# Relative-position products written in runs of seven, half-width warm-up matmuls, and four moves of the order in layer 1 of a two-layer attention kernel

## The chip, the cores and the metric

One Trainium2 chip, all 8 cores. Each core computes two of the sixteen images and none talks to another. The metric is the device time in microseconds of the slowest core; a time in a profile is taken from the first instruction of that core.

## The reference

Two residual attention layers on 16 images of 14 x 14 tokens and 192 channels, 12 heads of 16:

```python
x = x + layer0(group_norm(x))        # 32 groups
x = x + layer1(group_norm(x))

# layer 0: low-rank additions to the q and v weights
qkv = x @ qkv_w.T + qkv_b; q += x @ la_q.T @ lb_q.T; v += x @ la_v.T @ lb_v.T
# layer 1: each of q, k, v goes through a depthwise 3x3 convolution and a layer norm over the 16 of a head
q, k, v = (layer_norm(dwconv3x3(t)) for t in (q, k, v))
# both layers
attn  = q * scale @ k.T + rel_h[q, kh] + rel_w[q, kw]   # relative positions by row (axis 0) and column (axis 1)
out   = softmax(attn) @ v            # layer 1 adds q to out before the projection
return out @ proj_w.T + proj_b
```

## The kernel before

Every engine has its own program, written out in order; semaphores tie them together. TensorE (PE) does all products, ScalarE (ACT) copies out of PSUM, rounds and exponentiates, VectorE (DVE) reduces, normalises and takes differences, GpSimd (POOL) does side work, and SyncE (SP) issues the copies, one after the other. PSUM is shared by three small pools: `bank_a` (two tiles), `bank_b` (two double tiles) and `bank_c`. A tile of a pool may be written again when the engine that reads its last use has counted a semaphore; `a_wait_free(use)` waits for all earlier uses of that tile, in the order of the list `USES_A`.

**Precision.** q, k and the relative products are each split into a high part (rounded by ACT) and a low part (what is left, by DVE or POOL). SP copies high and low parts of q and k and of the two axes' products (`rel`) into the rows of `q_aug` and `k_aug`, ten copies for each image and layer, so that one product gives the whole score. `aug_loaded[i]` counts their landing.

**Relative products** (`relative(layer, axis)`): 14 products for each axis into a tile of `bank_b`, in two halves k. ACT writes the high half (L1073), DVE the low half (L853), both from PSUM into `rel`. For axis 0 a PSUM run of 14 goes to 14 neighbours in `rel`; for axis 1 the same run of 14 goes to elements that lie 14 apart.

**Attention** (`attention(layer)`, in the order of `attention_steps(layer)`): "first" is the scores of the first four heads (L543, two groups of four products into `bank_b`, reduced by DVE L881), "scores" a later head (L534, reduced by L874), "max" turns the maxima to a row (L561), which ACT writes into `q_aug` (L1086); "scoresT" makes the transposed scores (L571), ACT takes their exponential (L1114), "values" multiplies by v (L590), ACT copies out (L1106), DVE and POOL divide by the sums (L892 to L899, L1249), "project" multiplies by the output weights (L620 in layer 0, L646 in layer 1). "residual" (layer 1, L632 to L636) is what the result gets besides attention: x, the bias and q's projection, for image 0 ahead of the attention, for image 1 between the first scores; ACT saves it (`save_ahead`, L1093) and DVE adds it at the end (L949).

**Warm-ups** (`keep_warm`, L492): products of zeros in PE's program at the places of the table `WARM`, each 128 x 512 (128 x 196 ahead of the first "max"). The one at "aug" starts when the tile of the layer's first use of `bank_a` is free.

**Layer 1 ahead of its attention**: for q, k and v in turn a projection (L709), a convolution (L727), sums, centring, squares and the root (DVE L957, L963, L974, ACT L1176, L1145, L1148), and for q and k a scaling (DVE L979), a transposition on PE (L740) and a write-out (L988, L995). DVE's program there ends with: `variance(1)`, `relative(1, 0)`, `scale(1)`, `relative(1, 1)`, `channels_k`, `channel_sums(2)`, `centre(2)`; ACT's with `square(2)`, `save_ahead(0)`.

## Time and profile before

| | us |
|---|---|
| median of 2 runs (117.41 to 117.47) | 117.44 |
| the profiled execution, its own time | 116.83 |
| its span on the slowest core (core 5) | 114.8 |
| spans of the 8 cores | 113.1 to 114.8 |
| busy on core 5: PE, DVE, ACT, POOL | 105.4, 75.1, 56.3, 22.4 |
| the chain that ended last, by engine | PE 67%, DVE 17%, ACT 5%, nothing shown 5% |

The profile shows one execution, on its slowest core unless another is named. Its own time is 2.0 us more than the span, for what lies around the program. PE's busy time contains the warm-ups (two groups of wide ones with 7.3 and 7.1 us in the list of groups), so its 92% is no measure of the work that it has. PEclk is the clock granted to TensorE: 1.00 is 2.4 GHz, 0.50 is 1.2 GHz.

### The profile page before, as it was taken

The numbers are of one execution on the slowest core, as the hardware profiler recorded it, in microseconds if no ns is written. First come the engines' busy times: TensorE is split into PE (matmuls) and PEld (weight loads), VectorE is DVE, ScalarE is ACT, GpSimd is POOL, SyncE is SP. The second block draws the span as 40 slices with busy tenths as digits, with TensorE's granted clock in tenths as the row PEclk, the third lists the DMA queues.
The fourth block names the chain that finished last, engine by engine and source line by source line (L and its number), as shares of the span: only waits on it lengthen the run. The fifth ranks groups of instructions, "written<-read, shape, count | busy, mean of one in ns | idle before, by whom it ended". The sixth has DMA issues, their size and how long they took to land.

```text
span 114.8 us, 2384 instructions; the slowest of 8 cores (113.1 to 114.8 us)
## 1 busy us (share of the span) xinstructions
PE 105.4 (92%) x911; PEld 83.3 (73%) x916; DVE 75.1 (65%) x196; ACT 56.3 (49%) x96; POOL 22.4 (20%) x33
## 2 busy tenths in 40 slices
PE   5998999997789999989999999999999899999890
PEld 2664447993567887768589998898969678878580
DVE  5877144660868699469750367889956686994660
ACT  0435838441076888930313052584340778888600
POOL 8990033000000022240000000420016240222310
PEclk9997699999999999999999999999999999999999
DMA  2895004546854988201000000084566300000003
GB/s 69 168 197 175 0 0 121 157 138 188 220 157 85 290 283 282 72 16 18 0 0 6 0 0 0 3 234 127 157 191 182 108 0 6 3 0 6 0 12 93
DMA packets 7050, 10.80 MB, mean 94 GB/s; under 512 B 847, under 2 KB 6209, under 8 KB 7040
## 3 DMA queue, kind: packets, MB, share of 16 engines
q1 hardware_dynamic: 7040, 10.66, 33.1%
q8 instruction: 7, 0.11, 0.4%
q14 instruction: 3, 0.02, 0.1%
HBM read 4.56 MB, written 0.30 MB: 42 GB/s over the span
## 4 chain that ended last, share of the span: by engine, by line
PE 67%; DVE 17%; issue 5%; ACT 5%; DMA 1%; POOL 1%; DVEq 0%
PE bank_b L522 9%; PE bank_a L492 6%; PE bank_b L571 5%; DVE neg_max L874 5%; PE bank_a L709 5%; PE bank_a L598 5%; PE bank_b L727 5%; PE bank_b L492 4%; PE bank_c L590 4%; PE bank_a L534 3%; PE bank_c L727 2%; PE bank_c L709 2%; ACT q_aug L1086 2%; DVE sums_t L892 2%; PE bank_a L646 2%
## 5 line engine op out<-in xcount | busy, mean ns | idle before, releaser
L1114 ACT ACTIVATE probs<-bank_b 98x784 f32<-98x784 f32 x24 | 19.0, 808 | 2.6 <-PE bank_b L571 2.3
L874 DVE TENSOR_REDUCE neg_max<-bank_a 98x2 f32<-98x392 f32 x28 | 15.2, 558 | 4.6 <-PE bank_a L534 4.5
L571 PE MATMUL bank_b<-q_aug,k_aug 128*98 128x196 f32 x96 | 13.4, 264 | 1.3 <-ACT q_aug L1086 0.9
L1249 POOL TENSOR_TENSOR attn<-attn,sums 128x196 f32<-128x196 f32 x10 | 6.0, 600 | 43.2 <-DVE sums L899 40.6
L571 PEld LDWEIGHTS bank_b<-q_aug,k_aug 128*98 128x98 f32 x96 | 10.6, 163 | 2.7 <-ACT q_aug L1086 1.7
L590 PE MATMUL bank_c<-probs,v_aug 128*32 128x196 f32 x192 | 11.3, 334 | 1.0 <-ACT probs L1114 1.0
L522 PEld LDWEIGHTS bank_b<-full,rel_w 96*84 96x84 f32 x112 | 9.8, 162 | 0.7 <-issue 0.7
L522 PE MATMUL bank_b<-full,rel_w 96*84 96x56 f32 x112 | 10.1, 257 | 0.1
L534 PE MATMUL bank_a<-k_aug,q_aug 128*98 128x196 f32 x56 | 9.8, 267 | 0.1
L492 PE MATMUL bank_b<-idle 128*128 128x512 bf16 x21 | 7.3, 474 | 1.2 <-DVE idle L1002 1.2
L492 PE MATMUL bank_a<-idle 128*128 128x512 bf16 x23 | 7.1, 443 | 1.5 <-DMA q_aug<-rel 0.8
L534 PEld LDWEIGHTS bank_a<-k_aug,q_aug 128*98 128x98 f32 x56 | 6.9, 163 | 2.0 <-issue 1.4
L1086 ACT ACTIVATE q_aug<-bank_c 4x784 fp32r<-4x784 f32 x6 | 4.9, 814 | 7.1 <-PE bank_c L561 7.1
L590 PEld LDWEIGHTS bank_c<-probs,v_aug 128*32 128x32 f32 x192 | 6.4, 109 | 2.4 <-ACT probs L1114 1.7
L892 DVE STREAM_TRANSPOSE sums_t<-attn 128x224 f32<-128x224 f32 x12 | 4.9, 405 | 4.7 <-POOL attn L1249 4.5
L881 DVE TENSOR_REDUCE neg_max<-bank_b 98x4 f32<-98x784 f32 x4 | 3.7, 971 | 5.4 <-PE bank_b L543 5.4
L1073 ACT ACTIVATE rel<-bank_b 84x392 fp32r<-84x392 f32 x8 | 5.3, 668 | 3.1 <-PE bank_b L522 3.1
L874 DVE TENSOR_REDUCE neg_max<-bank_c 98x2 f32<-98x392 f32 x12 | 6.7, 556 | 0.1
L1274 POOL TENSOR_TENSOR low<-full,high 96x392 fp32r<-96x392 f32 x2 | 2.0, 1021 | 22.0 <-ACT high L1223 22.0
L853 DVE TENSOR_TENSOR rel<-bank_b,rel 84x392 fp32r<-84x392 f32 x8 | 5.4, 691 | 1.4 <-ACT rel L1073 1.4
L709 PE MATMUL bank_a<-w_qkv,xn_pad 97*126 97x192 f32 (+1 forms) x32 | 5.9, 330 | 0.2 <-DVE xn_pad L843 0.2
L957 DVE TENSOR_REDUCE ln_sum<-bank_b 98x48 f32<-98x768 f32 x2 | 1.9, 954 | 6.1 <-PE bank_b L727 6.1
(128 smaller groups left out, 200.0 us busy)
## 6 DMA issues: line engine op xcount, KB each, us to landing
conv_w<-in_conv_taps SPq DMA_DIRECT2D x3, 771.8 KB
q_aug<-rel SPq DMA_DIRECT2D x16, 128.6 KB
q_aug<-high SPq DMA_DIRECT2D x8, 147.0 KB
k_aug<-high SPq DMA_DIRECT2D x8, 147.0 KB
q_aug<-low SPq DMA_DIRECT2D x4, 147.0 KB
k_aug<-low SPq DMA_DIRECT2D x4, 147.0 KB
w_o<-in_w_o SPq DMA_DIRECT2D x2, 288.0 KB
w_qkv<-in_w_qkv SPq DMA_DIRECT2D x1, 432.0 KB
```

What stands on the lines that cost most here:

```text
L492: mm(tile[:], idle[:, 0:128], idle[:, 0:tile.shape[-1]], start=True, stop=True)
L522: ins = mm(tile_b(use)[0:REL_ROWS, k, n * IC * W:(n + 1) * IC * W], rel_w[:, 2 * layer + axis, H - 1 - at:2 * H - 1 - at, :], src, start=T ...
L534: ins = mm(tile_a(use)[0:HALF, z * T:(z + 1) * T], q_aug[:, n // 2, i, n % 2, z * HALF:(z + 1) * HALF], k_aug[:, n // 2, i, n % 2, :], sta ...
L571: ins = mm(tile_b(use)[0:HALF, m, z * T:(z + 1) * T], k_aug[:, p, i, m, z * HALF:(z + 1) * HALF], q_aug[:, p, i, m, :], start=True, stop=True)
L590: ins = mm(tile_c(quad)[32 * j:32 * j + 32], v_aug[:, z, i, 4 * q + j, :], probs[:, (2 * quad + j // 2) % PROBS, j % 2, z, :], start=(z == ...
L709: ins = mm(dst[0:HALO, z * C:(z + 1) * C], xn_pad[0:rows, i, k, z * HALF:z * HALF + HALO], w_qkv1[0:rows, k, t * C:(t + 1) * C], start=(k ...
L727: ins = mm(conv_tile(t)[0:HALF, b, n * ZN:(n + 1) * ZN], conv_w[:, m], conv_in[:, :, m].rearrange("p z i h -> p z (i h)"), start=True, sto ...
L874: v.tensor_reduce(neg_max[:, i, n // 4, :, n % 4], tile_a(use)[0:HALF, 0:2 * T].rearrange("p (z t) -> p z t", z=2), AX_X, ALU.max, negate= ...
L892: v.transpose(sums_t[:].rearrange("p b r -> p (b r)"), attn[:, i, q]).then_inc(sums_taken, 1)
L1086: s.activation(q_aug[0:2 * FP, f * FP:(f + 1) * FP, i], tile_a(use)[0:2 * FP, 0:T].unsqueeze(1).unsqueeze(1).to_broadcast([2 * FP, FP, 2, T]),
L1114: s.activation(probs[0:HALF, pair % PROBS].rearrange("p m z t -> p m (z t)"), tile_b(use)[0:HALF, :, 0:2 * T], ACT.Exp).then_inc(b_done_of ...
L1249: v.tensor_tensor(attn[:, i, q, 0:T], attn[:, i, q, 0:T], sums[:, q, 0:T], ALU.mult).then_inc(attn_ready, 1)
```

## The change

- `keep_warm` issues products of 128 x 256, and `WARM` counts these: most places have twice the number, which is the same work. Others differ: "low rank" 2 to 8, ("mean", 0, 0) 2 to 2, ("ln", 1) 4 to 2, ("aug", 1) 5 to 4, ("max", 1) 3 to 0, and a new place "weights" (6) between the group norm's variance and the wait for layer 0's weights. The zeros are half as many.
- `rel_views`: for axis 1 both engines go through the elements in another order, so that `rel` is written in runs of 7 neighbours and PSUM is read 56 elements apart.
- DVE, layer 1: `scale(1)` stands between the halves of `relative(1, 0)`.
- Layer 1's residual of image 1 is no more between "first" and the scores. Its two halves stand behind scores 5 and behind scores 6, in `bank_c` instead of `bank_a`; it is off the list `USES_A`, and ACT saves it after the second row of maxima.
- Layer 1's second projection of image 0 stands ahead of the last transposed scores.

```diff
-WARM = {"start": 8, "low rank": 2, ("mean", 0, 0): 2, ("var", 0, 0): 3, ("xn", 0): 6, ("rel", 0, 0): 0, ("rel", 0, 1): 0,
+WARM = {"start": 16, "weights": 6, "low rank": 8, ("mean", 0, 0): 2, ("var", 0, 0): 6, ("xn", 0): 12, ("rel", 0, 0): 0,
...
-    steps += [("residual", 1, 0), ("residual", 1, 1), ("scores", 0, 4), ("max", 0, 0), ("scores", 0, 5)] if layer else [
-        ("scores", 0, 4), ("scores", 0, 5), ("max", 0, 0)]
+    steps += [("scores", 0, 4), ("scores", 0, 5), ("residual", 1, 0) if layer else None, ("max", 0, 0), ("scores", 0, 6)]
+    steps += [("residual", 1, 1) if layer else None, ("scoresT", 0, 0), ("scores", 0, 7), ("scoresT", 0, 1)]
...
-        elif product == "residual" and n == 0:
-            uses += [("ahead", i)]
...
+        def ahead_tile(i):
+            return bank_c[:, 0] if i else tile_a(("ahead", 0))
...
-                "p k (n b m) -> p k n b m", b=IC, m=W)
+                "p k (n b m) -> p k n b m" if axis == 0 else "p k (n b m) -> p k b m n", b=IC, m=W)
...
-                             dst.rearrange("p b m (k n) -> p k n b m", k=2))
+                             dst.rearrange("p b m (k n) -> p k b m n", k=2))
...
-                    mm(tile[:], idle[:, 0:128], idle[:, 0:tile.shape[-1]], start=True, stop=True)
+                    mm(tile[:, 0:min(256, tile.shape[-1])], idle[:, 0:128], idle[:, 0:min(256, tile.shape[-1])],
+                       start=True, stop=True)
...
+            keep_warm(bank_b[0][:, 1], WARM["weights"])
...
-            relative(1, 0)
+            relative_low(1, 0, 0)
             scale(1)
+            relative_low(1, 0, 1)
             relative(1, 1)
...
             def attention(layer):
-                if layer:
-                    save_ahead(1)
                 save_max(layer, 0, 0)
...
                 save_max(layer, 0, 1)
+                if layer:
+                    save_ahead(1)
                 softmax(layer, 0, 2)
```

PE at the start of layer 1's attention, before: the warm-ups at "aug", the two "first" groups, and the residual of image 1.

```order
L492 MATMUL bank_a<-idle 128x512 [waits a_done1]
L492 MATMUL bank_a<-idle 128x512 x4
L543 MATMUL bank_b<-k_aug,q_aug 98x196 [waits aug_loaded0,b_done0,max_cleared,key_rows_spread]
L543 MATMUL bank_b<-k_aug,q_aug 98x196 x3
L543 MATMUL bank_b<-k_aug,q_aug 98x196 [waits b_done1]
L543 MATMUL bank_b<-k_aug,q_aug 98x196 x3
L632 MATMUL bank_a<-w_oq,full 98x192 [waits a_done1]
L634 MATMUL bank_a<-head_consts,xT 98x96 x2
L636 MATMUL bank_a<-w_oq,full 98x192
L632 MATMUL bank_a<-w_oq,full 98x192
L634 MATMUL bank_a<-head_consts,xT 98x96 x2
L636 MATMUL bank_a<-w_oq,full 98x192
```

The same place now (line numbers of the changed kernel: L496 is the warm-up, L548 "first", L539 scores, L641 to L645 the residual).

```order
L496 MATMUL bank_a<-idle 128x256 [waits a_done0]
L496 MATMUL bank_a<-idle 128x256 x3
L548 MATMUL bank_b<-k_aug,q_aug 98x196 [waits aug_loaded0,b_done0,max_cleared,key_rows_spread]
L548 MATMUL bank_b<-k_aug,q_aug 98x196 x3
L548 MATMUL bank_b<-k_aug,q_aug 98x196 [waits b_done1]
L548 MATMUL bank_b<-k_aug,q_aug 98x196 x3
L539 MATMUL bank_a<-k_aug,q_aug 98x196 [waits a_done0]
L539 MATMUL bank_a<-k_aug,q_aug 98x196
L539 MATMUL bank_a<-k_aug,q_aug 98x196 [waits a_done1]
L539 MATMUL bank_a<-k_aug,q_aug 98x196
L641 MATMUL bank_c<-w_oq,full 98x192 [waits centred_ready]
L643 MATMUL bank_c<-head_consts,xT 98x96 x2
```

The scores moved ahead of the residual, and the warm-ups wait for the other tile of `bank_a` (`a_done0` for `a_done1`): the layer's first use of `bank_a` is now scores 4, whose tile was last used by the residual of image 0.

DVE in layer 1, now, from the variance of k to k's write-out (L861 the low half of `rel`, L995 the scaling, L1011 the write-out).

```order
L990 TENSOR_REDUCE ln_ss<-ln_sq 98x48 [waits sq_ready]
L861 TENSOR_TENSOR rel<-bank_b,rel 84x7x4x14 [waits rel_high_ready]
L995 TENSOR_TENSOR ln_out<-ln_x,ln_rstd 98x768 [waits ln_rstd_ready]
L861 TENSOR_TENSOR rel<-bank_b,rel 84x7x4x14 [waits rel_high_ready]
L824 MEMSET scratch 1x1 [waits rel_low_ready]
L861 TENSOR_TENSOR rel<-bank_b,rel 84x56x7 [waits rel_high_ready] x2
L824 MEMSET scratch 1x1 [waits rel_low_ready]
L1011 TENSOR_SCALAR full<-bank_a,chan_consts 96x392 [waits a_full0]
```

Before, both rows of axis 0 (84x7x4x14) and the small memset stood ahead of the scaling, and axis 1 had that shape too.

PE at the end of layer 1, now (L598 values, L655 project, L576 transposed scores).

```order
L655 MATMUL bank_a<-w_o,attn 98x192 [waits a_done0,attn_ready]
L655 MATMUL bank_a<-w_o,attn 98x192 [waits a_done1]
L576 MATMUL bank_b<-q_aug,k_aug 98x196 [waits b_done0,a_done2]
L576 MATMUL bank_b<-q_aug,k_aug 98x196 x3
L655 MATMUL bank_a<-w_o,attn 98x192 [waits attn_ready]
L655 MATMUL bank_a<-w_o,attn 98x192
L576 MATMUL bank_b<-q_aug,k_aug 98x196 [waits b_done1,a_done2]
L576 MATMUL bank_b<-q_aug,k_aug 98x196 x3
L598 MATMUL bank_c<-probs,v_aug 32x196 [waits attn_taken,b_done1,b_done0]
```

The middle pair of L655 stood behind the last values before.

## Rows read from the trace of the kernel before

**Rows 1.** Spans and mean granted clock of two cores.

```profile
core 2: 113.7 us, clock 1.000
core 5: 114.8 us, clock 0.985
```

**Rows 2.** Stretches, core 5: sum and PE busy, PEclk, DMA share, GB/s.

```profile
9.00:10.00 1.00, 0.99 (x8) 1.00 0.67 214
10.00:11.00 1.00, 0.52 (x2) 0.67 0.11 40
```

**Rows 3.** Timeline, core 5: warm-ups and layer 0's first products (start, us).

```profile
9.20 0.15 DVE L834 TENSOR_TENSOR gd<-mv,bank_c 96x4 f32<-96x4 f32 x1 [1.27 <-PE bank_c L501]
10.48 2.74 PE L492 MATMUL bank_a<-idle 128*128 128x512 bf16 x6 [0.49 <-DVE w_qk L1022]
13.01 5.80 PE L598 MATMUL bank_a<-xn_pad,w_qk 96*96 96x392 f32 x16
```

**Rows 4.** Timeline, core 3, PE: the same warm-ups and products.

```profile
10.41 1.47 PE L492 MATMUL bank_a<-idle 128*128 128x512 bf16 x6 [0.60 <-DVE w_qk L1022]
11.76 3.53 PE L598 MATMUL bank_a<-xn_pad,w_qk 96*96 96x392 f32 x10
```

**Rows 5.** Chain that ended last, core 5 (start, us, what).

```profile
84.61 0.33 PE bank_a L636 x2
84.94 1.08 PE bank_a L492 x5
```

**Rows 6.** Timeline, core 5: end of layer 0's relative products, start of attention.

```profile
23.70 0.85 ACT L1073 ACTIVATE rel<-bank_b 84x392 fp32r<-84x392 f32 x1 [0.55 <-PE bank_b L522]
24.57 1.67 SPq L410 DMA_DIRECT2D q_aug<-rel  x2
26.86 1.90 PE L492 MATMUL bank_a<-idle 128*128 128x512 bf16 x8 [0.58 <-ACT v_aug L1099]
28.71 0.94 PE L543 MATMUL bank_b<-k_aug,q_aug 128*98 128x196 f32 x8
32.73 0.60 PE L571 MATMUL bank_b<-q_aug,k_aug 128*98 128x196 f32 x4 [0.55 <-ACT q_aug L1086]
```

**Rows 7.** Groups of instructions by line: count, busy us, mean ns.

```profile
L957 DVE TENSOR_REDUCE ln_sum<-bank_b 98x48 f32<-98x768 f32 x2 | 1.9, 954 | 6.1 <-PE bank_b L727 6.1
```

**Rows 8.** Timeline, core 5: DVE, ACT and SP ahead of layer 1's attention.

```profile
76.66 1.03 DVE L853 TENSOR_TENSOR rel<-bank_b,rel 84x392 fp32r<-84x392 f32 x2
77.15 0.24 ACT L1148 ACTIVATE ln_rstd<-ln_rstd 98x48 f32<-98x48 f32 x1
77.85 0.96 DVE L979 TENSOR_TENSOR ln_out<-ln_x,ln_rstd 98x768 f32<-98x768 f32 x1
78.06 3.43 SPq L410 DMA_DIRECT2D q_aug<-rel  x4
78.72 1.67 DVE L853 TENSOR_TENSOR rel<-bank_b,rel 84x392 fp32r<-84x392 f32 x2
85.73 0.47 ACT L1093 ACTIVATE y_ahead<-bank_a 98x384 f32<-98x384 f32 x1
```

**Rows 9.** Timeline, core 5: start and end of layer 1's attention.

```profile
85.93 0.94 PE L543 MATMUL bank_b<-k_aug,q_aug 128*98 128x196 f32 x8
86.55 1.86 DVE L881 TENSOR_REDUCE neg_max<-bank_b 98x4 f32<-98x784 f32 x2 [1.61 <-PE bank_b L543]
90.66 0.61 PE L571 MATMUL bank_b<-q_aug,k_aug 128*98 128x196 f32 x4 [0.37 <-ACT q_aug L1086]
94.26 0.83 ACT L1114 ACTIVATE probs<-bank_b 98x784 f32<-98x784 f32 x1 [0.70 <-PE bank_b L571]
105.11 1.09 PE L571 MATMUL bank_b<-q_aug,k_aug 128*98 128x196 f32 x8
105.81 1.54 ACT L1114 ACTIVATE probs<-bank_b 98x784 f32<-98x784 f32 x2
108.30 1.54 PE L646 MATMUL bank_a<-w_o,attn 128*98 128x192 f32 x8
```

More of the change, by code:

```diff
@@ L70 @@
 GN_AT = 400
-WARM = {"start": 8, "low rank": 2, ("mean", 0, 0): 2, ("var", 0, 0): 3, ("xn", 0): 6, ("rel", 0, 0): 0, ("rel", 0, 1): 0,
-        ("aug", 0): 8, ("max", 0): 6, ("mean", 1, 0): 2, ("mean", 1, 1): 0, ("var", 1, 0): 0, ("var", 1, 1): 1, ("xn", 1): 3,
-        ("conv", 0): 0, ("conv", 1): 0, ("ln", 0): 4, ("ln", 1): 4, ("rel", 1, 0): 0, ("rel", 1, 1): 0,
-        ("aug", 1): 5, ("max", 1): 3}
+WARM = {"start": 16, "weights": 6, "low rank": 8, ("mean", 0, 0): 2, ("var", 0, 0): 6, ("xn", 0): 12, ("rel", 0, 0): 0,
+        ("rel", 0, 1): 0, ("aug", 0): 16, ("max", 0): 6, ("mean", 1, 0): 4, ("mean", 1, 1): 0, ("var", 1, 0): 0,
+        ("var", 1, 1): 2, ("xn", 1): 6, ("conv", 0): 0, ("conv", 1): 0, ("ln", 0): 8, ("ln", 1): 2, ("rel", 1, 0): 0,
+        ("rel", 1, 1): 0, ("aug", 1): 4, ("max", 1): 0}
 def attention_steps(layer):
@@ L100, in attention_steps @@
         steps += [("max", 1, 2), ("values", 1, 0), ("project", 0, 0)] if last else [fill[3]]
-    steps += [("scoresT", 1, 4), ("scoresT", 1, 5), ("values", 1, 1), ("values", 1, 2), ("project", 0, 1), ("project", 0, 2)]
+    steps += [("scoresT", 1, 4), ("project", 0, 1) if layer else None, ("scoresT", 1, 5), ("values", 1, 1)]
+    steps += [("values", 1, 2), None if layer else ("project", 0, 1), ("project", 0, 2)]
     steps += [("project", 1, q) for q in range(QUADS)]
@@ L198, in build @@
         conv_w = sb("conv_w", [HALO, TR, HALF])
-        idle = sb("idle", [128, 512], BF16)
+        idle = sb("idle", [128, 256], BF16)
         x_tok = sb("x_tok", [HALF, G, 2, C])
@@ L584, in values @@
                     pe.wait_ge(ones_set, 1)
+                if (layer, i, q) == (1, 0, 0):
+                    pe.wait_ge(ahead_taken, 1)
                 if quad % (G * QUADS) < G * QUADS - 1 and quad:
@@ L625, in project_residual @@
             def project_residual(i, z):
-                use = ("ahead", i)
-                if z == 0:
-                    a_wait_free(pe, use)
+                if (i, z) == (0, 0):
+                    a_wait_free(pe, ("ahead", 0))
+                elif (i, z) == (1, 0):
+                    pe.wait_ge(centred_ready, 6)
                 half = slice(z * HALF, (z + 1) * HALF)
-                dst = tile_a(use)[0:HALF, z * C:(z + 1) * C]
+                dst = ahead_tile(i)[0:HALF, z * C:(z + 1) * C]
                 mm(dst, full[0:CK + 1, 0, i, 0, half], w_oq[0:CK + 1, 0, :], start=True, stop=False)
@@ L637, in project_residual @@
                 if z:
-                    ins.then_inc(a_full_of(use), 1)
+                    ins.then_inc(ahead_full if i else a_full_of(("ahead", 0)), 1)
             def project_attn(i, q):
@@ L944, in add_ahead @@
             def add_ahead(i):
-                a_wait_done(dve, ("ahead", i))
+                if i:
+                    dve.wait_ge(ahead_taken, 1)
+                else:
+                    a_wait_done(dve, ("ahead", 0))
                 for z in range(2):
@@ L1090, in save_ahead @@
             def save_ahead(i):
-                use = ("ahead", i)
-                a_wait_full(act, use)
-                s.activation(y_ahead[:, i].rearrange("p z c -> p (z c)"), tile_a(use)[0:HALF, 0:2 * C], ACT.Copy
-                             ).then_inc(a_done_of(use), 1)
+                if i:
+                    act.wait_ge(ahead_full, 1)
+                else:
+                    a_wait_full(act, ("ahead", 0))
+                s.activation(y_ahead[:, i].rearrange("p z c -> p (z c)"), ahead_tile(i)[0:HALF, 0:2 * C], ACT.Copy
+                             ).then_inc(ahead_taken if i else a_done_of(("ahead", 0)), 1)
             def save_values0(i):
@@ L1122, in attention @@
                     ln_rstds(2)
-                for p in range(FP):
-                    softmax(layer, 0, p)
+                softmax(layer, 0, 0)
+                softmax(layer, 0, 1)
                 save_max(layer, 0, 1)
+                if layer:
+                    save_ahead(1)
                 softmax(layer, 0, 2)
```

21 lines of the change are left out of this document (12 added, 9 removed).

## The prediction

> **What bounds the kernel now.** I read the spans of the cores first, because the slowest core sets the time: core 5 needs 114.8 us and had less clock than core 2, which needs 113.7 and had all of it [rows 1]. The stretches of core 5 say where: TensorE is granted 1.00 (2.4 GHz) up to 10 us, then the mean of the next microsecond is 0.67, on the way to 0.50 (1.2 GHz), although PE had been busy for 0.99 of the microsecond before; what it had done were the small products of the group norm, then it waited for the weights [rows 2, 3]. The six warm-ups after that wait take 2.74 us on core 5 and 1.47 on core 3, which kept its clock [rows 3, 4]. Next I read the chain that ended last. It is PE for two thirds, and much of that is PE running warm-ups or side products while somebody waits for what stands behind them: 5 warm-ups ahead of layer 1's "first", directly behind the residual [rows 5]. The rest are hand-overs between PE, ACT and DVE, for which I took the timeline place by place.
>
> **Start of layer 0.** A wide warm-up costs 2.74 / 6 = 0.46 us at half clock [rows 3] and 1.08 / 5 = 0.216 at full clock [rows 5]; the new ones are half of that. "Low rank" grows by the equal of two wide ones (0.43 to 0.92 us), "mean" shrinks by one (0.22), and the zeros, half as many, let PE begin about 0.1 earlier. DVE waited 1.27 us for PE's mean [rows 3], so what is left lies on the path: 0.1 to 0.6 us. The clock rises near this place, so I take the lower part, **+0.2**. "Weights" adds 6 x 0.108 = 0.65 us where PE waited 0.49 for the weights [rows 3]; behind it core 3 has 11.76 - 10.41 = 1.35 us for six warm-ups that need 1.30 [rows 4], so 0.05 are spare and about **+0.1** is left. In return the idle time in which the clock fell is filled. If it then holds, core 5 gains what it lost against core 3: (13.01 - 10.48) - (11.76 - 10.41) = **-1.18** [rows 3, 4]. The bounds are 0 and -1.18 there, and 0 on cores that kept the clock; I take the whole, because the place where it fell is the one that is filled. "xn", "var" and layer 0's "aug" are the same work in shorter pieces: 0.
>
> **Runs of seven.** In axis 0 two low halves take 1.03 us, in axis 1 1.67 [rows 8], from the same number of PSUM elements; ACT's axis 1 half takes 0.85 [rows 6]. The two axes differ in where they write (runs of 14 against single elements 14 apart) and what DVE reads from SBUF. Now the odd stride goes to PSUM. The nearest row is DVE's sum over 768 PSUM elements 48 apart, 954 ns [rows 7], where its maxima over 784 PSUM elements in a row take 1.86 / 2 = 0.93 us [rows 9]: nothing lost. So I take 0.52 us for each DVE half and 0.50 for ACT's; the bounds are these and no gain at all.
>
> The Trainium skill ("SBUF — State Buffer", section "Door 1: The DMA port swizzle") has SBUF in lines of 16 bytes and PSUM in lines of 8, and says that non-contiguous PSUM accesses are significantly slower, for matmuls. The trace agrees for SBUF, if the lines are what makes axis 1 dear (1.67 us against 1.03 [rows 8]); for a DVE read of PSUM it does not [rows 7]. By that rule the halves of axis 1 would stay near 0.85 and the sum would lose the gain that I take from them in layer 1, which is one of the rivals below.
>
> In layer 0 ACT's last half ends at 23.70 + 0.50 = 24.20 instead of 24.55, DVE's at 24.72, and SP issues the last two copies from 24.22 on, 0.84 each (1.67 for two), so the last one goes 0.35 earlier [rows 6]. But ahead of "first" PE still runs the warm-ups from 26.86 on, 16 x 0.108 = 1.73 us, to 28.6; "first" was at 28.71 [rows 6]. The cover eats the gain: **-0.1** (0 to -0.35).
>
> **Layer 1 up to "first".** The root of k's variance is there at 77.15 + 0.24 = 77.39, and the scaling started at 77.85 because both low halves of axis 0 stood ahead of it [rows 8]. Now one stands ahead: scaling 77.42 to 78.38, second half to 78.9, axis 1 twice 0.52 from about 79.0, so DVE reaches k's write-out at 80.06 instead of 78.72 + 1.67 = 80.39 [rows 8]: 0.33 earlier. SP is not held up: its first copy of `rel` runs to 78.9, and the second needs the low half that is now there at 78.9 [rows 8]. But its four copies fill it to 81.5 as before, so the copies of k that follow start at most 0.3 earlier. PE saves (4 - 1) x 0.216 = 0.65 at "ln" and would be through with the residual of image 0 at 84.94 - 0.65 = 84.3 [rows 5].
>
> Here the order changes who waits. The warm-ups at "aug" now wait for `a_done0`, the tile of image 0's residual, which ACT saves behind `square(2)`. That save ended at 85.73 + 0.47 = 86.20 [rows 8], later than the old "first" at 85.93 [rows 9], which didn't need it. It moves with DVE by 0.33, to 85.87. So PE stands idle from 84.3 to about 85.9, then runs 4 x 0.108 = 0.43 of warm-ups, and "first" is at 86.38, **+0.45**. Behind it on PE waits everything; the copies' landing is no longer the end. If the evictions gain nothing it is +1.0; if in a run the copies held "first" more than the warm-ups did, about 0.
>
> **From "first" to the first transposed scores.** Before: 90.66 - 85.93 = 4.73 us, with the two residual halves of image 1 among them, 1.0 us each (in the chain three pieces of a third of a microsecond; the last piece of image 0 is in [rows 5]). Layer 0, without residual, needs 32.73 - 28.71 = 4.02 [rows 6, 9]. Now one half runs while DVE takes the first maxima, which end at 86.55 + 1.86 - 85.93 = 2.48 after "first" [rows 9]: free. The other stands behind scores 6, which waits for DVE's maxima of scores 4, half the size of one of those two and about 0.55 later; 0.2 for scores 6 (two products of the eight that take 0.94 [rows 9]) and 1.0 for the half make 4.25 or a little more. So **-0.45** (0 to -0.7): the gain of the split pays for the later "first" and no more. ACT's save of image 1 (0.47 [rows 8]) goes between the second row of maxima and an exponential that waited 0.70 for PE anyway [rows 9]: 0, or 0.47 if that cover is gone. Behind the first transposed scores the order is the old one.
>
> **End.** One projection is 4 of the 8 pieces of 1.54 us [rows 9], without their drain 0.65. Moved ahead of the last transposed scores it delays them by 0.65. ACT's two last exponentials run back to back to 105.81 + 1.54 = 107.35, the second from about 106.55 [rows 9]; its scores, there at 105.11 + 1.09 = 106.2 before [rows 9], would come at 106.85, so it ends 0.3 to 0.35 later, and with it the last values; then PE has 0.65 less to do. The last quotient on DVE also moves by 0.35 and still comes just in time for the last product. **-0.3** (0 to -0.5).
>
> **Sum.** Core 5: 0.2 + 0.1 - 1.18 - 0.1 + 0.45 - 0.45 - 0.3 = -1.28, so 113.5; a core like core 2, without the clock's part, 113.7 - 0.1 = 113.6. The slowest is then at 113.6, 1.2 less than 114.8. The profiled execution took 116.83, so 115.6. The two runs shown have a median of 117.44, 0.6 above it. Part of that may be more of the stretch at half clock (which goes), part may be the arrival of the inputs (which stays); I carry a third of it and forecast **115.8 us**, 114.9 to 116.5 in this case.
>
> **Rivals.**
> 1. The clock still falls on at least one of the eight cores at the start. For it: a busy PE did not protect core 5 [rows 2], and "low rank" with its tiny products is still there. Against it: more warm-ups and no idle stretch. That core then misses the -1.18: 115.8 + 1.0 = 116.8 (to 117.3).
> 2. The change doesn't do what it says in axis 1: PSUM read with a stride costs what SBUF did. "First" at +1.0 instead of +0.45, and 0 for -0.1 in layer 0: 116.4. The row on DVE speaks against it [rows 7]; for a strided PSUM read by ACT there is none. The rule of the Trainium skill above ("SBUF — State Buffer") would lead here.
> 3. Slower: the clock falls in the new gap of 1.6 us ahead of "first". Before, PE had no gap there, only warm-ups [rows 5]. At half clock the warm-ups (0.43), "first" (0.9), two heads' scores (0.4) and the half residual (1.0) take 2.7 us more, less what DVE hides: between 1.2, as at the start, and 2.7. That gives 117.0 to 118.5, slower than before from 1.65 on.
> 4. Better: the runs shown lost their 0.6 to the clock as well, and layer 1's "first" is held by the copies as before, so that the split shows in full: 115.6 - 0.5 = 115.1 or less, some 114.8.
>
> **How the numbers follow.** Chances: forecast 0.50, clock at the start 0.20, stride 0.08, gap 0.12, better 0.10. To leave no more than 2 in 10 out, the range goes to 114.6 below and 117.5 above. A measurement of this kernel can tell about 2% from no change, which is 115.1 here: all of "better" and a third of the forecast lie below (0.27). Slower by 2% would be 119.8, which only the gap on a core that also loses the clock at the start reaches (0.03). The rest, 0.70, is within.
>
> **What would show it.** Granted clock 1.00 on all cores from 8 to 14 us; otherwise rival 1. L1073 and L853 of axis 1 at 0.50 and 0.52 us; otherwise rival 2. Layer 0's "first" right behind its warm-ups. In layer 1 the scaling at once behind the root, PE idle for 1.5 us or so ahead of four short warm-ups that start with the end of ACT's save, at full clock (otherwise rival 3); from "first" to the transposed scores 4.2 to 4.3 us; the last exponential 0.3 later and the end 0.3 earlier. The prediction is wrong if the two terms of layer 1, which cancel, are sized wrongly against each other, or if the clock decides the slowest core elsewhere.

## The result, and the profile after

The changed kernel took 116.13 us (median of 11 executions), the kernel before 117.56 beside it: a ratio of 0.988, with a 95% interval of 0.984 to 0.992. So it is faster by about 1.2%, less than the 2% that a verdict asks for; the forecast of 115.8 is 0.3 away. A kernel's median time is over all its executions; ratios, ranges and counts, where nothing else is said, leave out executions in which one die was disturbed or which took over 1.5% more than the kernel's fastest.

The time of one execution hangs on the clock more than on the change. A fall is a place where the granted clock goes from 1.00 to 0.50. A core's mean clock of 0.985 means one fall in the middle of its work, with 3.4 us at 0.50, and 0.97 twice as much; 0.995 to 0.999 is a fall in the last microseconds, when PE has done. Sorted by that, with 35 executions of before that ran beside kernels of this study:

| executions | no core fell | one core or more fell |
|---|---|---|
| before | 8: 115.55 to 116.06 us | 27: 116.43 to 117.46 us |
| changed | 1 (the profiled one): 115.05 us | 11: 115.82 to 116.75 us |

By core it is the same picture: those without a fall have a median span of 112.7 us against 113.2 before, those with one 113.9 (25 of 96 cores) against 114.9 (49 of 280). The gain is therefore 0.5 to 0.7 us where no clock falls, the latter from a single execution. Falls are still there in nearly every execution, and one costs 1.2 us by these medians, where it cost 1.7 before. Where they are now is the first thing to find out.

Spans and granted clock of three cores of the changed kernel:

```profile
core 0: 112.9 us, clock 0.996
core 2: 112.1 us, clock 1.000
core 5: 112.1 us, clock 1.000
```

The slowest core before had 114.8 us at 0.985, the slowest with all its clock 113.7 [rows 1]. The next rows are stretches of core 0 of the changed kernel (PE busy is the second number, PEclk the third from the end):

```profile
9.00:10.00 1.00, 1.00 (x13) 0.94 (x11) 0.91 (x6) 0.12 (x1) 0.29 (x1) 1.00 0.81 273
10.00:11.00 1.00, 1.00 (x11) 0.83 (x10) 0.79 (x3) 0.97 (x3) 0.00 (x0) 1.00 0.43 138
83.00:84.00 1.00, 0.00 (x0) 0.00 (x0) 0.00 (x0) 1.00 (x2) 0.12 (x1) 1.00 0.67 195
```

At 10 us, where core 5 fell [rows 2], PE is busy throughout and the clock is 1.00. From 83 to 84 us PE does nothing at all.

Medians over the eight cores, by where one product starts and the next begins, in us:

| stretch | before | changed | difference |
|---|---|---|---|
| group norm's mean to q/k products | 3.21 | 3.19 | 0.0 |
| q/k products to layer 0's "first" | 15.68 | 15.22 | -0.46 |
| layer 0's "first" to layer 1's relative products | 44.85 | 44.90 | +0.05 |
| these to layer 1's "first" | 12.46 | 12.66 | +0.20 |
| "first" to the first transposed scores | 4.73 | 4.21 | -0.52 |
| these to the last output product | 20.78 | 20.59 | -0.19 |
| from there to the end | 3.34 | 3.41 | +0.07 |

The places behind the differences, in the timeline of core 0 of the changed kernel (start, us, what, idle time and who ended it). First the warm-ups at "aug" and "first" in layer 0, then in layer 1 the two low halves of axis 0 with the scaling between them, axis 1, and k's write-out, the answers to [rows 6] and [rows 8]:

```profile
25.35 1.92 PE L496 MATMUL bank_a<-idle 128*128 128x256 bf16 x16 [0.58 <-ACT v_aug L1118]
27.02 0.98 PE L548 MATMUL bank_b<-k_aug,q_aug 128*98 128x196 f32 x8
...
75.03 0.56 DVE L861 TENSOR_TENSOR rel<-bank_b,rel 84x392 fp32r<-84x392 f32 x1
75.79 0.96 DVE L995 TENSOR_TENSOR ln_out<-ln_x,ln_rstd 98x768 f32<-98x768 f32 x1 [0.20 <-ACT ln_rstd L1167]
76.67 0.56 DVE L861 TENSOR_TENSOR rel<-bank_b,rel 84x392 fp32r<-84x392 f32 x1
...
77.38 1.03 DVE L861 TENSOR_TENSOR rel<-bank_b,rel 84x392 fp32r<-84x392 f32 x2
...
78.58 1.28 DVE L1011 TENSOR_SCALAR full<-bank_a,chan_consts 96x392 f32<-96x392 f32 x2
```

In layer 0 it is not the warm-ups' start that moved. Core 4, PE before and after: its relative products, the warm-ups at "aug" and "first".

```profile
16.66 5.00 PE L522 MATMUL bank_b<-full,rel_w 96*84 96x56 f32 x56
24.86 1.90 PE L492 MATMUL bank_a<-idle 128*128 128x512 bf16 x8 [0.58 <-ACT v_aug L1099]
27.14 0.94 PE L543 MATMUL bank_b<-k_aug,q_aug 128*98 128x196 f32 x8 [0.38 <-issue]
```

```profile
17.06 5.00 PE L527 MATMUL bank_b<-full,rel_w 96*84 96x56 f32 x56
25.26 1.92 PE L496 MATMUL bank_a<-idle 128*128 128x256 bf16 x16 [0.58 <-ACT v_aug L1118]
26.93 0.98 PE L548 MATMUL bank_b<-k_aug,q_aug 128*98 128x196 f32 x8
```

The warm-ups start 8.20 us behind the relative products in both, when ACT has saved v. "First" came at 10.48 before and comes at 9.87 now. Before, it started 0.09 us after the last copy of image 0 had landed, on all eight cores (10.06 to 10.48); now the copies are there at 9.58 to 9.82, and on all cores but one "first" comes at 9.87 or 9.88, directly behind the warm-ups.

In layer 1 axis 1 takes 1.03 us for two halves, not 1.67. In front of it the scaling now waits 0.20 for ACT's root, and a second low half stands behind it. ACT's axis-1 half, ACT's save, and what PE does meanwhile:

```profile
77.03 0.53 ACT L1090 ACTIVATE rel<-bank_b 84x392 fp32r<-84x392 f32 x1 [0.84 <-PE bank_b L527]
...
83.72 0.47 ACT L1112 ACTIVATE y_ahead<-bank_a 98x384 f32<-98x384 f32 x1
```

```profile
82.17 0.49 PE L645 MATMUL bank_a<-w_oq,full 96*98 96x192 f32 x2
84.24 0.61 PE L496 MATMUL bank_a<-idle 128*128 128x256 bf16 x4 [1.58 <-ACT y_ahead L1112]
84.61 0.97 PE L548 MATMUL bank_b<-k_aug,q_aug 128*98 128x196 f32 x8
```

PE is idle for 1.58 us on this core, 1.56 to 1.58 on all eight; the copies of image 0 had landed 0.4 to 0.85 us ahead of "first". Last the end, where the new wait is:

```profile
104.92 0.87 PE L598 MATMUL bank_c<-probs,v_aug 128*32 128x196 f32 x16
105.03 0.82 ACT L1133 ACTIVATE probs<-bank_b 98x784 f32<-98x784 f32 x1 [0.19 <-PE bank_b L576]
...
108.84 0.57 PEld L655 LDWEIGHTS bank_b<-w_o,attn 128*98 128x98 f32 x4 [0.17 <-DVE attn L938]
```

### The profile page after: what moved, and what is told of

Read it like the earlier page. It is cut to its first block, busy times and chain, and to the rows that moved or that the text cites. A ratio compares the mean times of both kernels' runs of the same rounds, so it can differ in the third digit from the quotient of the medians.

```text
span 112.9 us, 2477 instructions; the slowest of 8 cores (112.1 to 112.9 us)
## 1 busy us (share of the span) xinstructions
PE 103.4 (92%) x960; PEld 86.9 (77%) x960; DVE 73.7 (65%) x196; ACT 55.1 (49%) x96; POOL 22.4 (20%) x33
## 4 chain that ended last, share of the span: by engine, by line
PE 65%; DVE 18%; ACT 11%; issue 3%; DVEq 0%
PE bank_b L576 9%; PE bank_c L598 7%; PE bank_b L496 6%; PE bank_a L606 5%; PE bank_b L527 4%; PE bank_a L718 4%; ACT probs L1133 4%; PE bank_a L539 4%; PE bank_a L496 3%; DVE neg_max L894 3%; DVE ln_x L979 3%; DVE ln_ss L990 3%; PE bank_b L736 2%; DVE ln_sum L973 2%; PE bank_a L616 2%
## 5 line engine op out<-in xcount | busy, mean ns | idle before, releaser
L576 PE MATMUL bank_b<-q_aug,k_aug 128*98 128x196 f32 x96 | 13.7, 267 | 0.9 <-ACT q_aug L1103 0.5
L576 PEld LDWEIGHTS bank_b<-q_aug,k_aug 128*98 128x98 f32 x96 | 10.8, 164 | 2.1 <-ACT q_aug L1103 1.2
L598 PE MATMUL bank_c<-probs,v_aug 128*32 128x196 f32 x192 | 11.4, 334 | 0.7 <-ACT probs L1133 0.7
L539 PE MATMUL bank_a<-k_aug,q_aug 128*98 128x196 f32 x56 | 9.6, 265 | 0.1
L496 PE MATMUL bank_b<-idle 128*128 128x256 bf16 x48 | 8.2, 321 | 1.1 <-DVE idle L1018 1.1
L539 PEld LDWEIGHTS bank_a<-k_aug,q_aug 128*98 128x98 f32 x56 | 6.8, 163 | 2.0 <-issue 1.2
L598 PEld LDWEIGHTS bank_c<-probs,v_aug 128*32 128x32 f32 x192 | 6.4, 109 | 2.1 <-ACT probs L1133 0.9
L496 PE MATMUL bank_a<-idle 128*128 128x256 bf16 x42 | 5.4, 274 | 2.2 <-ACT y_ahead L1112 1.6
L496 PEld LDWEIGHTS bank_b<-idle 128*128 128x128 bf16 x48 | 5.2, 118 | 2.5 <-DVE idle L1018 1.1
L496 PEld LDWEIGHTS bank_a<-idle 128*128 128x128 bf16 x42 | 3.9, 99 | 3.3 <-ACT y_ahead L1112 1.9
```

Source lines behind the costliest of these rows:

```text
L496: mm(tile[:, 0:min(256, tile.shape[-1])], idle[:, 0:128], idle[:, 0:min(256, tile.shape[-1])], start=True, stop=True)
L539: ins = mm(tile_a(use)[0:HALF, z * T:(z + 1) * T], q_aug[:, n // 2, i, n % 2, z * HALF:(z + 1) * HALF], k_aug[:, n // 2, i, n % 2, :], sta ...
L576: ins = mm(tile_b(use)[0:HALF, m, z * T:(z + 1) * T], k_aug[:, p, i, m, z * HALF:(z + 1) * HALF], q_aug[:, p, i, m, :], start=True, stop=True)
L598: ins = mm(tile_c(quad)[32 * j:32 * j + 32], v_aug[:, z, i, 4 * q + j, :], probs[:, (2 * quad + j // 2) % PROBS, j % 2, z, :], start=(z == ...
```

## The experiments

The theory: the gain is a sum of small parts, each in its stretch, and the clock, held at the start by the new warm-ups, falls in the new gap of layer 1 instead. Each kernel is judged by the stretches above and by the clock of its cores. Where one has the warm-ups on `bank_a[1]`, it is the changed kernel with the edit of the second experiment below and one more.

**The changed kernel again**, for a second trace.

> The changed kernel once more, unaltered, for a second trace of it. Theory (the timed runs, 1.1 us above its first profiled run, lose that in the gap of TensorE ahead of layer 1's first scores, where the clock falls on some cores): one to four cores show a granted clock of 0.5 for 3.4 us that begins between 83 and 87 us, with the stretch from the first scores to the first transposed ones at 4.7 to 5.4 us on them in place of 4.21, and spans of 113.6 to 114.2 us; no core shows a fall at 9 to 14 us. Rival (the clock still falls behind the group norm, as on two cores of the kernel before): a fall at 10 to 14 us, and q/k products 4.2 us behind the mean in place of 3.2. If no core's clock falls in this run either, it tells nothing between the two.

It took 115.82 us. Cores 2 and 3 fell, at 83.9 and 84.1 us; none fell at the start. Core 3, stretches and PE's timeline:

```profile
83.00:84.00 1.00, 0.00 (x0) 0.00 (x0) 0.00 (x0) 0.97 (x2) 0.34 (x1) 1.00 0.56 168
84.00:85.00 1.00, 0.98 (x6) 0.83 (x7) 0.00 (x0) 0.00 (x0) 0.92 (x2) 0.57 0.48 147
85.00:86.00 1.00, 1.00 (x8) 1.00 (x8) 0.32 (x1) 0.00 (x0) 0.84 (x3) 0.50 0.46 143
```

```profile
84.02 0.97 PE L496 MATMUL bank_a<-idle 128*128 128x256 bf16 x4 [1.57 <-ACT y_ahead L1112]
84.64 1.67 PE L548 MATMUL bank_b<-k_aug,q_aug 128*98 128x196 f32 x8
```

The idle time is the same 1.57 us; here the clock goes to 0.50 behind it, the warm-ups take 0.97 instead of 0.61 and "first" 1.67 instead of 0.97. "First" is at 12.91 us behind the relative products (12.66 on the other cores) and the transposed scores 5.17 behind it (4.20): 0.25 + 0.97 = 1.2 us for one fall. That is about the difference between 115.05 and the other executions (0.8 to 1.7). So the third rival came true in this execution, at the lower end of its price. Where the clock fell in the ten other executions with a fall isn't traced; that none fell in the next kernel points to the same place.

**Layer 1's warm-ups on another tile**, one that has been free for long:

```diff
-                use = attention_uses_a(layer)[0]
+                use = attention_uses_a(layer)[layer]
```

> The changed kernel with layer 1's four warm-ups ahead of the first scores on bank_a[1], which has been free for long, in place of bank_a[0], which is free only when ScalarE has saved image 0's residual. Theory (the warm-ups' wait for that save, not the copies, holds the first scores): the warm-ups run directly behind the residual products and the first scores wait for image 0's copies, which landed 0.3 to 0.9 us ahead of them: the stretch from the relative products to the first scores falls from 12.66 to 11.8 to 12.35 us, by core; the next stretch (first scores to first transposed scores, 4.21 us) stays within 0.15; span of a core without a fall 112.4 to 111.9 us. Rival (another input holds the first scores, DVE's or ScalarE's): 12.6 us stays. Rival (the clock falls in the gap of TensorE there, as it now has no wait that moves): a granted clock of 0.5 for 3 to 4 us behind 84 us on one core or more, and some 1.2 us longer spans on those.

It took 114.67 us, 0.978 of before (0.973 to 0.984), and no core fell in its three executions of 114.33 to 114.95. "First" came 12.07 to 12.43 us behind the relative products, median 12.16. Core 3, PE:

```profile
82.22 0.60 PE L496 MATMUL bank_a<-idle 128*128 128x256 bf16 x4
83.75 0.95 PE L548 MATMUL bank_b<-k_aug,q_aug 128*98 128x196 f32 x8 [0.92 <-DMA k_aug<-low]
```

So the wait for the save cost 0.5 us by itself (12.66 against 12.16), and the falls behind it another 1.1 (116.13 against 115.05). With one index altered the change gives 2.5 us (117.19 to 114.67) where it gave 1.4. The idle time is still there, 0.9 to 1.3 us long and behind the warm-ups instead of ahead of them. Whether its length or its place saves the clock isn't told apart: in the kernel without the six at "weights", below, four cores have 1.44 to 1.64 us of it there, and none of them fell.

**Fourteen warm-ups there instead of four**, to fill it:

```diff
-        ("rel", 1, 1): 0, ("aug", 1): 4, ("max", 1): 0}
+        ("rel", 1, 1): 0, ("aug", 1): 14, ("max", 1): 0}
```

> As the kernel with the warm-ups on bank_a[1], with 14 of them in place of 4, so that they fill what the wait for the save left empty (10 more by 0.109 us, 1.09 us). Theory: the first scores follow the last warm-up on most cores, 12.3 to 12.4 us behind the relative products, 0.3 us ahead of the changed kernel's and 0 to 0.5 behind the kernel with 4; TensorE's gap shrinks from 1.6 to under 0.5 us. Rival (the clock falls in that gap in most executions of the changed kernel and costs more than the 0.3): the timed runs come out nearer to the fastest one of 115.05 than the changed kernel's 116.13, by 0.5 us or more, and fewer cores show a mean clock under 0.99. If the clock falls elsewhere, the timed runs gain only the 0.3.

A miss: 116.03 us, 0.993 (0.988 to 0.998), with no core fallen. "First" came at 12.92 to 13.52 us, 1.0 later than with four, and not because of the warm-ups. Core 0, PE, SP's queue, and the DMA queues from 81 to 83 us:

```profile
82.44 1.69 PE L496 MATMUL bank_a<-idle 128*128 128x256 bf16 x14
85.17 0.96 PE L548 MATMUL bank_b<-k_aug,q_aug 128*98 128x196 f32 x8 [1.03 <-DMA k_aug<-low]
```

```profile
81.68 4.41 SPq L414 DMA_DIRECT2D q_aug<-rel  x4
```

```profile
q1 hardware_dynamic: 319, 0.43, 73.7%
q8 instruction: 1, 0.02, 4.8%
```

Image 0's copies landed late: 83.68 us for all but two pieces, which landed at 84.45 and 84.92. Among them lies one packet of the instruction queue, 16 KB, 1.52 us long, from 81.59 on; on all eight cores it begins 3.1 to 3.9 us ahead of "first". In the kernel with four there is none in the last 10 us. SP's four issues behind it take 4.41 us, with four warm-ups 3.41.

**The same fourteen, with ten fewer earlier in PE's program.**

```diff
-        ("rel", 0, 1): 0, ("aug", 0): 16, ("max", 0): 6, ("mean", 1, 0): 4, ("mean", 1, 1): 0, ("var", 1, 0): 0,
-        ("var", 1, 1): 2, ("xn", 1): 6, ("conv", 0): 0, ("conv", 1): 0, ("ln", 0): 8, ("ln", 1): 2, ("rel", 1, 0): 0,
+        ("rel", 0, 1): 0, ("aug", 0): 16, ("max", 0): 6, ("mean", 1, 0): 2, ("mean", 1, 1): 0, ("var", 1, 0): 0,
+        ("var", 1, 1): 2, ("xn", 1): 6, ("conv", 0): 0, ("conv", 1): 0, ("ln", 0): 0, ("ln", 1): 2, ("rel", 1, 0): 0,
```

> As the kernel with 14 warm-ups on bank_a[1] ahead of layer 1's first scores, but with ten fewer earlier in TensorE's program (8 ahead of the normalised q heads, 2 ahead of the mean), so that the 14 end at the same place of the program as the 4 did. Theory (the copies of image 0 landed 1 us later with 14 because the ten extra instructions moved a 16 KB load of TensorE's instructions in among them): no load on the instruction queue in the last 5 us ahead of the first scores, copies of image 0 there 11.8 to 12.2 us behind the relative products in place of 12.7 to 13.3, first scores at 12.2 to 12.5. Rival (the warm-ups themselves slow the copies): copies at 12.7 to 13.3 us as with 14, whatever is taken away earlier. Rival (ten fewer warm-ups cost elsewhere): a fall of the clock between 55 and 76 us on some core.

On seven cores "first" came at 12.02 to 12.51 us, with no packet of the instruction queue in the 10 us ahead of it. Core 0, PE, SP's queue and the DMA queues of the same 2 us:

```profile
82.40 1.69 PE L496 MATMUL bank_a<-idle 128*128 128x256 bf16 x14
84.16 0.95 PE L548 MATMUL bank_b<-k_aug,q_aug 128*98 128x196 f32 x8
```

```profile
81.81 3.41 SPq L414 DMA_DIRECT2D q_aug<-rel  x4
```

```profile
q1 hardware_dynamic: 334, 0.45, 74.8%
```

The copies are on time with fourteen warm-ups, so it isn't the warm-ups that slow them: the delay came and went with the place of the instruction load in PE's program. The filled gap gains nothing by itself, as "first" waits for the copies either way. The Trainium skill ("Runtime: NRT & Kernel Launch", section "Instruction fetch mechanics") says that the sequencer fetches its instructions in blocks of 16 KiB over a queue of its own and that crossing a block is mostly hidden. The trace agrees on the block, and not on the cost here: 1.0 us, where the load stands among copies for which PE waits.

The second rival came true on the eighth core: without the eight warm-ups ahead of the normalised q heads its clock fell at 69.1 us, in 0.74 us of idle, and stayed at 0.50 for 23.9 us:

```profile
core 4: 122.2 us, clock 0.902
```

Three of its four executions took 124.2 to 124.5 us, each with one core (a different one) at 0.902; the fourth, without, 114.89. That the missing warm-ups did it is suggested by the place and not shown: the kernel before, with its warm-ups there, has three executions in which two to four cores show a mean clock of 0.825 to 0.895. Why the clock stayed down so long isn't known.

**Before with the new warm-ups alone**: the whole new table, `idle` with 256 columns, and

```diff
-                    mm(tile[:], idle[:, 0:128], idle[:, 0:tile.shape[-1]], start=True, stop=True)
+                    mm(tile[:, 0:min(256, tile.shape[-1])], idle[:, 0:128], idle[:, 0:min(256, tile.shape[-1])],
+                       start=True, stop=True)
...
             group_norm_var(0, 0, G)
+            keep_warm(bank_b[0][:, 1], WARM["weights"])
```

> The kernel before with the changed kernel's warm-ups alone: 256 columns each, the new counts, six more ahead of the wait for the weights; nothing else. Theory (the warm-ups hold the clock at the start in some executions and place layer 0's first scores; the rest is not theirs): the layer-0 stretch between the q/k products and the first scores goes from 15.4 to 15.8 to about 15.3 to 15.6 us, layer 1's stretches stay as before (12.3 to 12.9, 4.73, 24.1 us), a core without a fall takes 113.0 to 113.4 us, and the time is 0.2 to 0.8 us under the one before, less than the 1.4 of the whole change. Rival (the gain is the clock's, so the warm-ups'): the time falls by 1.2 us or more and every core's clock stays at 1.0 to the end. Rival (the warm-ups do nothing): within 0.1 us, cores with 0.985 as before.

116.08 us, 0.990 (0.987 to 0.994), 1.1 us under the one before and more than expected, and no core fell in its seven executions of 115.77 to 116.50. In layer 1 the stretch to "first" stays (12.41), but the one behind it is 4.46, not 4.73: three warm-ups ahead of the first row of maxima are gone. So the warm-ups hold the clock at the start, and alone, with no gap behind a late save, they give nearly what the whole change gave (0.990 against 0.988). That is the clock's: cores without a fall have a median span of 113.3 us here and 113.2 before. They also give half of what I had put down to the residual's split.

**Without the six at "weights"** (warm-ups on `bank_a[1]`).

```diff
-WARM = {"start": 16, "weights": 6, "low rank": 8, ("mean", 0, 0): 2, ("var", 0, 0): 6, ("xn", 0): 12, ("rel", 0, 0): 0,
+WARM = {"start": 16, "weights": 0, "low rank": 8, ("mean", 0, 0): 2, ("var", 0, 0): 6, ("xn", 0): 12, ("rel", 0, 0): 0,
```

> The kernel with layer 1's warm-ups on bank_a[1] (in whose runs no core's clock fell) without the six warm-ups ahead of the wait for the weights. Theory (these six hold the clock at the start): the clock falls again behind the group norm on one to three cores in most executions, mean clock 0.985 there, q/k products 4.2 us behind the mean in place of 3.2, and the time is 115.3 to 115.8 us in place of 114.67. Rival (the doubled warm-ups ahead of the low-rank products and the normalised image suffice): no fall, q/k products 3.1 to 3.25 us behind the mean, 114.5 to 114.8 us.

116.28 us, 0.991 (0.985 to 0.996): three executions with a core fallen (115.80 to 116.35) and three without (115.03 to 115.29). In the profile it is core 5, at 10.6 us, PE:

```profile
9.34 0.31 PE L515 MATMUL bank_c<-gd_sq,chan_consts 96*96 96x4 f32 x2
10.13 2.35 PE L496 MATMUL bank_a<-idle 128*128 128x256 bf16 x12 [0.48 <-DVE w_qk L1038]
```

It is the picture of before [rows 3]: idle until the weights are there, then warm-ups at half clock, 2.35 us where core 4 took 1.48. The six are what holds the clock there; the doubled ones around them are not enough. The executions without a fall are still 0.1 to 1.0 us behind those with the six; in the profile image 0's copies of layer 1 landed 11.8 to 12.5 us behind the relative products, later on some cores than in the second experiment (11.8 to 12.2), though k's write-out starts at the same 6.62. Why they scatter isn't known.

**Runs of 14 again.**

```diff
-                "p k (n b m) -> p k n b m" if axis == 0 else "p k (n b m) -> p k b m n", b=IC, m=W)
+                "p k (n b m) -> p k n b m", b=IC, m=W)
...
-                             dst.rearrange("p b m (k n) -> p k b m n", k=2))
+                             dst.rearrange("p b m (k n) -> p k n b m", k=2))
```

> The changed kernel with the relative products read and written in runs of 14 again; everything else stays. Theory (the gain is a sum of small parts, this one worth about 0.3 us in layer 1): the two axis-1 halves go back to 0.82 to 0.85 us on both engines, DVE's k write-out starts 0.25 to 0.5 us later, and the stretch from layer 1's relative products to its first scores grows from 12.66 to 12.95 to 13.3 us; in layer 0 the stretch from the q/k products to the first scores grows from 15.2 to 15.3 to 15.6 us; the other stretches stay. Span of a core without a fall of its clock 112.4 to about 112.9 us. Rival (the copies of image 0 or the warm-ups cover it): halves at 0.82 to 0.85, but both stretches within 0.1 us of the changed kernel's. Rival (the gain is the clock's): spans differ only where a core's clock fell.

117.6 us, 1.003 (0.998 to 1.007): with this one part undone the whole gain is gone. Halves of axis 1 on core 0, DVE and ACT:

```profile
77.32 1.57 DVE L861 TENSOR_TENSOR rel<-bank_b,rel 84x392 fp32r<-84x392 f32 x2
```

```profile
76.97 0.85 ACT L1090 ACTIVATE rel<-bank_b 84x392 fp32r<-84x392 f32 x1 [0.53 <-PE bank_b L527]
```

"First" of layer 1 came 13.2 us behind the relative products (+0.54), layer 0's +0.25. That is 0.8 of the 1.5 us between the medians, and its cores have the spans of before again, 113.3 us without a fall and 114.9 with one; the rest isn't put down to a place. PE's idle time ahead of the warm-ups is 2.11 us now, and four of cores 0 to 5 (the other two began their work late) fell at 84.5 to 85.6 us, like core 1, whose transposed scores came 5.39 us behind "first":

```profile
85.19 0.73 PE L496 MATMUL bank_a<-idle 128*128 128x256 bf16 x4 [2.11 <-ACT y_ahead L1112]
85.57 1.67 PE L548 MATMUL bank_b<-k_aug,q_aug 128*98 128x196 f32 x8
```

**Before with runs of seven alone**: the same diff the other way round, in the kernel before.

> The kernel before with the runs of seven alone, in the relative products' two reads. Theory: VectorE's two axis-1 halves go from 1.67 to about 1.05 us together, k's write-out from 6.98 to 6.35 us behind the relative products, layer 1's first scores from 12.46 to 11.8 to 12.2 us behind them (image 0's copies hold them there, and the longer warm-ups end before); the layer-0 stretch falls from 15.68 by 0.1 to 0.3; the clock still falls at the start on some cores, so the time is 0.5 to 0.9 us under the one before. Rival (nothing but the clock tells): within 0.2 us of it.

117.0 us, 0.998 (0.993 to 1.003). k's write-out is 6.37 us behind the relative products instead of 6.98, the two halves of axis 1 take 1.06 us, layer 0's stretch is 15.30. In layer 1 "first" comes at 12.10, not below: the five wide warm-ups, of which the last ends there, hold it, and the copies had landed 0.4 to 0.5 us earlier; the next stretch takes 0.14 of this back (4.87 for 4.73). Cores 3 and 7 fell at 10.5 us. The part is real on cores without a fall (a median span of 112.8 us against 113.2) and doesn't tell in the time, 0.3 us less where 0.5 to 0.9 was expected, since the fallen cores set it (114.8 against 114.9).

**The scaling of k behind both halves again** (warm-ups on `bank_a[1]`).

```diff
-            relative_low(1, 0, 0)
+            relative(1, 0)
             scale(1)
-            relative_low(1, 0, 1)
```

> The kernel with layer 1's warm-ups on bank_a[1], and VectorE's scaling of k behind both low halves of axis 0 again, as before; runs of seven stay. Theory (the interleaving gives the scaling the time in which VectorE otherwise waits for ScalarE's second half, some 0.2 to 0.4 us of the 0.53 that k's write-out came earlier): k's write-out starts 6.8 to 7.0 us behind the relative products in place of 6.62, the first scores follow at 12.3 to 12.6 in place of 12.16, and nothing else moves; span about 112.2 us. Rival (all of it is the runs of seven, whose undoing moved k's write-out by 0.53): k's write-out stays within 0.05 of 6.62.

The opposite of what I expected: k's write-out starts at 6.37 us, 0.25 earlier than with the scaling in between. Core 0, DVE:

```profile
74.33 1.02 DVE L861 TENSOR_TENSOR rel<-bank_b,rel 84x392 fp32r<-84x392 f32 x2
...
75.50 0.96 DVE L995 TENSOR_TENSOR ln_out<-ln_x,ln_rstd 98x768 f32<-98x768 f32 x1
76.38 1.05 DVE L861 TENSOR_TENSOR rel<-bank_b,rel 84x392 fp32r<-84x392 f32 x2
```

Behind both halves the scaling finds the root ready and axis 1 follows at once; between them it waits 0.20 and leaves a half of 0.55 for later. "First" came at 11.90 us, 0.26 earlier too. One execution took 114.79 us.

**Both halves of image 1's residual behind "first" again** (warm-ups on `bank_a[1]`).

```diff
-    steps += [("scores", 0, 4), ("scores", 0, 5), ("residual", 1, 0) if layer else None, ("max", 0, 0), ("scores", 0, 6)]
-    steps += [("residual", 1, 1) if layer else None, ("scoresT", 0, 0), ("scores", 0, 7), ("scoresT", 0, 1)]
+    steps += [("residual", 1, 0), ("residual", 1, 1)] if layer else []
+    steps += [("scores", 0, 4), ("scores", 0, 5), ("max", 0, 0), ("scores", 0, 6)]
+    steps += [("scoresT", 0, 0), ("scores", 0, 7), ("scoresT", 0, 1)]
```

> The kernel with layer 1's warm-ups on bank_a[1], and both halves of image 1's residual product directly behind the first scores again, ahead of every other product. Theory (the split hides each half behind a wait): the stretch from layer 1's first scores to the first transposed ones goes from 4.18 to 4.4 to 4.5 us (the kernel before with the new warm-ups took 4.46, and 4.73 with the three long ones of before); nothing else moves; a span some 0.25 us longer. Rival (VectorE's maxima set that stretch, not TensorE): 4.18 stays.

4.65 us from "first" to the transposed scores, against 4.18: the split is worth 0.47, more than expected, probably since one more head's scores stand ahead of the first row of maxima than in the kernel with 4.46. The time was 114.93 us.

**The output product of image 0 back at its old place** (warm-ups on `bank_a[1]`).

```diff
-    steps += [("scoresT", 1, 4), ("project", 0, 1) if layer else None, ("scoresT", 1, 5), ("values", 1, 1)]
-    steps += [("values", 1, 2), None if layer else ("project", 0, 1), ("project", 0, 2)]
+    steps += [("scoresT", 1, 4), ("scoresT", 1, 5), ("values", 1, 1)]
+    steps += [("values", 1, 2), ("project", 0, 1), ("project", 0, 2)]
```

> The kernel with layer 1's warm-ups on bank_a[1], and image 0's second output product of layer 1 behind the last values product again. Theory (the move is worth 0.1 to 0.2 us, not 0.3, since VectorE's last quotient then holds the last output product): the stretch from the first transposed scores of layer 1 to the last output product's start goes from 20.60 to 20.75 to 20.85 us, that from there to the end from 3.40 to 3.30 to 3.40; span 0.05 to 0.2 us longer. Rival (the move is worth nothing): 20.60 and 3.40 stay. Rival (the move gave 0.3 and something else took part of it): 20.9 us or more.

20.86 us to the last output product's start, 3.31 from there: the move gives 0.27 and the end takes 0.09 back, 0.18 in sum. The time was 115.18 us.

**The best of these, timed**: the diffs of the second experiment and of the scaling together.

> The kernel with layer 1's warm-ups on bank_a[1] and the scaling of k behind both low halves, timed. Theory: 0.26 us under the 114.67 of the kernel with the scaling in between, so 114.3 to 114.7 us, 0.973 to 0.980 of the time before, with no core's mean clock at 0.985 in the runs that count. Rival (the 0.26 falls to the copies' scatter): 114.6 to 114.9.

114.82 us, 0.984 (0.978 to 0.990), in executions from 114.62 to 115.31 without a fall. It beats the kernel before, all six lie below 11 of the 12 executions of the changed kernel, and it isn't told apart from the version with the scaling in between (0.978, 0.973 to 0.984): the copies of image 0 land between 11.6 and 12.2 us behind the relative products, with the scaling in between at 11.8 to 12.2. The rival fits, the theory doesn't.

## Why the prediction was right, and where it was not

The time fell into the range, 0.3 from the forecast, but that is luck: two errors nearly cancel. The sum without a fall came out 0.55 lower than reckoned, and a fall that I had given a chance of 0.12 added 1.1.

1. **The clock at the start: right.** The six at "weights" hold it (with them no core was seen to fall at the start in eleven profiles, without them 5 of 24 cores in three). Their price, +0.3 with the longer "low rank", was not seen: the mean starts at 8.2 us against 8.5 (medians of cores that scatter by 0.8), and from there to the q/k products it is 3.19 against 3.21.
2. **Runs of seven: right.** 0.53 us on ACT and 0.56 on DVE against my 0.50 and 0.52. Read with a step, PSUM costs them next to nothing more than in a row (axis 0, 0.48 to 0.50 and 0.54 to 0.57). What was dear is the other side: the same elements read in a row and written 14 apart take 0.82 to 0.88 and 0.81 to 0.85. The rule on PSUM of the Trainium skill ("SBUF — State Buffer", section "Door 1: The DMA port swizzle"), which I had weighed for these reads too, doesn't hold for them. No run tries it for a matmul, of which the page speaks.
3. **Layer 0's "first", -0.1: too small.** The stretch fell by 0.46 in the median over the cores, by 0.40 on average, of which 0.33 lie behind the relative products. The step that failed is "the cover eats the gain". I took the old "first" to be held by the warm-ups, as on core 5 both lie together: reckoned end of the warm-ups 28.6, last copy 28.62, "first" 28.71. The copies held it, on every core, and on some 0.4 us longer than there. The warm-ups start where they started; the copies, which go earlier behind shorter halves, now land within them. Runs of seven alone gave 0.38; undoing them cost 0.25.
4. **Layer 1 up to "first", +0.45: right in kind, too dear.** The save holds it, PE is idle for 1.58 us (1.6 forecast), and +0.30 is what core 5, from which I reckoned, would pay (12.36 to 12.66); over all cores it is +0.20, as the copies held the others longer before. The -0.33 on k's write-out (measured -0.35) is a sum of -0.61 from the runs and +0.25 from the scaling's new place; my working held both and named only the sum, so the loss stood in it unseen.
5. **"First" to the transposed scores, -0.45: right in size (-0.52), wrong in parts.** I gave it all to the split; 0.27 is three warm-ups that left the table, which I didn't reckon (4.73 to 4.46).
6. **End, -0.3: too large.** It is -0.12, 0.18 for the move alone. I wrote that the last quotient "still comes just in time"; PE waits 0.17 for it.
7. **The chances.** Without a fall the sum came to 115.05, not 115.6, in the one execution that had none. But I gave the gap's fall 0.12, and a fall came in 11 of 12 executions, in the traced one in this gap. What spoke for it stood in my own step on layer 1, an idle time of 1.6 us ahead of PE's work. I weighed it as a mishap where it was the rule, and named 117.0 to 118.5 for it, slower or no faster than before; on the lower sum it came to 116.13.

## What to carry to other kernels

Look at what a warm-up waits for before counting it as cover: one that waits for a late reader's tile warms nothing while it waits, and here one index made 1.4 us out of that. Before a gain is called eaten by a cover, see on every core which of the two ended last: on the one core that I read the warm-ups and the copies ended together, on the others the copies were later and the gain was free. And count instructions: ten more warm-ups moved an instruction load among the copies and cost 1.0 us.
